# A cross network on 32 looked-up fields: one more split item per tile, by VectorE, and a new order of each tile's slot

## The edit

Item (1, 2) of layer 1 is now split too, with its difference by VectorE: twelve split items per tile, five of them by VectorE. The order of the slot is changed: (1, 4) stands before (2, 0), and (1, 6) and (1, 7) one place earlier. ScalarE copies looked-up rows and repeats fields after (2, 1) instead of (0, 0), takes x after (1, 7), keeps layer 0 after (1, 5). VectorE's sums stand elsewhere (`ADD_LAST_AFTER`, `SUM_KEPT_AFTER`, `SUM_LAST_AFTER`), GpSimd's tail is after (1, 3), and its eight lookups are distributed otherwise among its seven items. The order of the first loads of tile 1 and 2 is changed, and `spare` is dropped for a part of `kept`.

```diff
--- before.py
+++ after.py
@@ -77,8 +77,8 @@
 
 
 TAIL = (0, -1)
-SLOT = [(1, 0), (1, 1), (1, 2), (1, 3), (2, 0), (2, 1), (1, 4), (2, 2), (0, 0), TAIL, (1, 5),
-        (0, 1), (2, 3), (2, 4), (1, 6), (2, 5), (1, 7), (2, 6), (2, 7)]
+SLOT = [(1, 0), (1, 1), (1, 2), (1, 3), (1, 4), (2, 0), (2, 1), (2, 2), (0, 0), TAIL, (1, 5),
+        (0, 1), (2, 3), (1, 6), (2, 4), (1, 7), (2, 5), (2, 6), (2, 7)]
 
 EARLY = {-1: [TAIL, (0, 0), (0, 1)],
          0: [(1, 0), (1, 1), (0, 0), (1, 2), TAIL, (1, 3), (0, 1), (1, 4), (1, 5), (1, 6), (1, 7)]}
@@ -91,22 +91,22 @@
 SPLIT = (BY_POOL, BY_DVE)
 RING = (4, 4, 2)
 BY_POOL_ITEMS = [(1, 3), (2, 1), (2, 2), (2, 3), (1, 6), (2, 5), (2, 7)]
-BY_DVE_ITEMS = [(2, 0), (1, 5), (2, 4), (2, 6)]
-SPLIT1 = [(1, 3), (1, 5), (1, 6)]
+BY_DVE_ITEMS = [(1, 2), (2, 0), (1, 5), (2, 4), (2, 6)]
+SPLIT1 = [(1, 2), (1, 3), (1, 5), (1, 6)]
 LAST_BY_DVE = [(2, 2), (2, 5), (2, 7)]
 
-FOUR_AFTER, X_AFTER, SQUARES_AFTER = (0, 0), (1, 6), (2, 7)
-H0_AFTER, H1_AFTER, KEPT0_AFTER, KEPT1_AFTER = (2, 5), (2, 7), (2, 2), (2, 7)
-
-ADD_LAST_AFTER = (2, 1)
-SUM_KEPT_AFTER = (2, 2)
-SUM_LAST_AFTER = (2, 6)
+FOUR_AFTER, X_AFTER, SQUARES_AFTER = (2, 1), (1, 7), (2, 7)
+H0_AFTER, H1_AFTER, KEPT0_AFTER, KEPT1_AFTER = (2, 5), (2, 7), (1, 5), (2, 7)
+
+ADD_LAST_AFTER = (1, 4)
+SUM_KEPT_AFTER, SUM_KEPT_AT_END = (1, 3), (2, 3)
+SUM_LAST_AFTER = (2, 7)
 LOW_BEHIND = 2
 KEPT = 4
 
-SPLIT_TAIL_AFTER = (2, 2)
-LOOKUPS_AFTER = ((0, 0, 4, 0, 0, 1, 3),
-                 (1, 2, 0, 0, 0, 2, 3))
+SPLIT_TAIL_AFTER = (1, 3)
+LOOKUPS_AFTER = ((0, 2, 0, 1, 1, 2, 2),
+                 (1, 0, 3, 1, 0, 1, 2))
 
 
 def kind_of(item, last):
@@ -251,7 +251,6 @@
         xrows = sb("xrows", [XROWS, COLS])
 
         shifted, shifted_at = sb_at("shifted", [P, GROUP, COLS])
-        _, spare_at = sb_at("spare", [P, COLS])
         spread, spread_at = zip(*[sb_at(f"spread{p}", [P, CHUNKS, COLS]) for p in range(2)])
         prod = [sb(f"prod{r}", [P, ITEM, COLS]) for r in range(RING[WHOLE])]
         tail, tail_at = sb_at("tail", [P, COLS])
@@ -268,7 +267,7 @@
             unsplit.append(raw)
             low[BY_POOL].append(over(f"low{BY_POOL}{r}", [P, ITEM, COLS], F32R, raw_at))
 
-        kept = sb("kept", [P, KEPT, COLS])
+        kept, kept_at = sb_at("kept", [P, KEPT, COLS])
         acc_last = sb("acc_last", [P, COLS])
         z_kept, z_kept_at = sb_at("z_kept", [P, batch])
         z_last, z_last_at = sb_at("z_last", [P, batch])
@@ -278,7 +277,7 @@
 
         z_low = [over("z_kept_low", [P, batch], F32R, z_kept_at), over("z_last_low", [P, batch], F32R, z_last_at)]
         z_high = [[over("z_high00", [P, TOP1], F32R, tail_at), over("z_high01", [P, TOP1], F32R, tail_high_at)],
-                  [over("z_high10", [P, TOP1], F32R, tail_parts_at), over("z_high11", [P, TOP1], F32R, spare_at)]]
+                  [over("z_high10", [P, TOP1], F32R, tail_parts_at), over("z_high11", [P, TOP1], F32R, kept_at + COLS * BYTES)]]
         WT = [P, 2 * TOP1]
         wt1 = over("wt1", WT, F32, shifted_at)
         wt1_low = over("wt1_low", WT, F32R, shifted_at)
@@ -464,12 +463,12 @@
 
             sp.wait_ge(s_first, 2 * len(FIRST_ORDER))
             sp.wait_ge(s_xcols, 16 * 2)
-            load_spread((0, 1), 0)
+            for g in range(2):
+                load_spread((0, 1), g)
             store_x((0, 2))
-            load_spread((0, 1), 1)
+            load_spread((0, 1), 2)
             load_shifted((0, 2))
-            for g in range(2, GROUPS):
-                load_spread((0, 1), g)
+            load_spread((0, 1), 3)
             for g in range(GROUPS - 1):
                 load_spread((0, 2), g)
             with sp.Fori(0, BLOCKS - 1) as i:
@@ -1303,7 +1302,7 @@
                             waiting = None
                     if plan.kind(s, item) == BY_DVE:
                         waiting, behind = item, 0
-                    if item == ((2, 0) if last else SUM_KEPT_AFTER) and s[1] > START and s[1] % TILES_PER_BLOCK == 0:
+                    if item == (SUM_KEPT_AT_END if last else SUM_KEPT_AFTER) and s[1] > START and s[1] % TILES_PER_BLOCK == 0:
                         sum_kept(after(s, -1))
                     if item == ((2, 0) if last else ADD_LAST_AFTER) and s[1] >= START:
                         add_last(after(s, -2))
```

## The computation

```python
def _cin_forward(x, Ws, bs):            # x: 1024 x 32 fields x 16
    x0 = x
    h = x
    xs = []
    for i in range(n_layers):               # three layers of 128 outputs
        B, F, E = x0.shape
        G = h.shape[1]
        z = (x0[:, :, None, :] * h[:, None, :, :]).reshape(B, F * G, E)
        y = jax.nn.relu(jnp.einsum('oc,bce->boe', Ws[i], z) + bs[i][None, :, None])
        if i != n_layers - 1:
            half = y.shape[1] // 2
            x_keep, h = (y[:, :half, :], y[:, half:, :])
        else:
            x_keep, h = (y, y)
        xs.append(x_keep)
    return jnp.sum(jnp.concatenate(xs, axis=1), axis=2)

e = jnp.stack([tbl_0[ids[:, 0]], ..., tbl_31[ids[:, 31]]], axis=1)
z = _cin_forward(e, [W0, W1, W2], [b0, b1, b2])
h = jnp.concatenate([z, dense_ctx], axis=1)
h = jnp.maximum(h @ W_top1 + b_top1, 0.0)   # 272 x 512
h = jnp.maximum(h @ W_top2 + b_top2, 0.0)   # 512 x 256
y = h @ W_top3                              # 256 x 1
```

## The kernel as it stood

| | before |
|---|---|
| time, median of 3 runs | 1032.12 us (1030.26 to 1033.97) |
| profiled execution: time, span | 1030.72 us, 1028.9 us |
| granted TensorE clock, mean | 0.987 |
| TensorE busy (matmuls) | 978.2 us, 95% |
| VectorE busy | 903.3 us, 88% |
| GpSimd busy | 822.5 us, 80% |
| ScalarE busy | 617.3 us, 60% |
| DMA | 176.28 MB, mean 171 GB/s |

### Its profile

One profiled execution on the slowest core, in us unless ns is written; L12 is line 12 of the kernel. 1 busy time (PEld: TensorE's weight loads), 2 busy tenths in 40 slices (PEclk: granted clock), 3 DMA queues, 4 the chain that ended last, 5 costly groups with the idle time before them and its releaser, 6 DMA issues.

```text
span 1028.9 us, 12263 instructions
## 1 busy us (share of the span) xinstructions
PE 978.2 (95%) x3517; PEld 642.1 (62%) x3517; DVE 903.3 (88%) x821; ACT 617.3 (60%) x758; POOL 822.5 (80%) x527
## 2 busy tenths in 40 slices
PE   3887999999989999999999999998999999999988
PEld 3843666666656666666666666665666666666565
DVE  4355999998997999998999999998899899999882
ACT  2154666666655666665657676675557676675553
POOL 7677889898969989898998989897988866666640
PEclk9998999999999999999999999999999999999999
DMA  8099888799988888798989989898879989799000
GB/s 163 6 206 205 196 195 188 165 204 198 202 176 179 184 191 190 160 202 192 203 174 200 202 179 199 178 200 182 184 161 196 204 180 201 175 204 227 2 0 1
DMA packets 42869, 176.28 MB, mean 171 GB/s; under 512 B 15522, under 2 KB 20130, under 8 KB 22372
## 3 DMA queue, kind: packets, MB, share of 16 engines
q1 hardware_dynamic: 34660, 173.96, 77.2%
q0 software_dynamic: 8192, 2.11, 2.1%
HBM read 172.89 MB, written 3.15 MB: 171 GB/s over the span
## 4 chain that ended last, share of the span: by engine, by line
POOL 32%; PE 31%; issue 19%; DMA 8%; DVE 6%; ACT 3%; SPq 2%; POOLq 0%; DVEq 0%; ACTq 0%
POOL low L528 18%; POOL looked_up L518 12%; PE y L667 12%; PE y L676 10%; PE y L693 5%; DMA looked_up<-in_tbl,ids_now 4%; DMA spread<-xcols 2%; POOL tail_parts L537 2%; PE xT L624 2%; DVE unsplit L1211 1%; DMA xcols<-xrows 1%; DVE low L1219 1%; SPq L450 1%; DVE prod L1211 1%; PE xT L636 0%
## 5 line engine op out<-in xcount | busy, mean ns | idle before, releaser
L528 POOL TENSOR_TENSOR low<-unsplit,high 128x1024 fp32r<-128x1024 f32 x224 | 534.9, 2401 | 85.5 <-ACT high L905 83.8
L905 ACT CAST high<-unsplit 128x1024 fp32r<-128x1024 f32 x224 | 235.1, 1049 | 156.0 <-DVE unsplit L1211 150.2
L518 POOL DMA_INDIRECT looked_up<-in_tbl,ids_now x256 | 245.9, 960 | 79.7 <-issue 71.7
L667 PE MATMUL y<-prod,w1T 128*128 128x512 f32 x640 | 294.3, 598 | 3.2 <-ACT kept L894 2.2
L1211 DVE TENSOR_TENSOR unsplit<-spread,h 128x1024 f32<-128x1024 f32 x224 | 268.8, 1212 | 4.1 <-DMA spread<-xcols 2.8
L676 PE MATMUL y<-high,w2T_high 128*128 128x512 f32 x512 | 204.6, 400 | 5.4 <-DVE acc_last L1244 3.6
L693 PE MATMUL y<-low,w2T_high 128*128 128x512 f32 x512 | 194.0, 469 | 15.1 <-POOL low L528 10.2
L676 PE MATMUL y<-high,w2T_low 128*128 128x512 f32 x512 | 203.8, 398 | 0.0
L1211 DVE TENSOR_TENSOR prod<-spread,h 128x1024 f32<-128x1024 f32 x160 | 188.7, 1211 | 16.1 <-DMA spread<-xcols 10.9
L667 PEld LDWEIGHTS y<-prod,w1T 128*128 128x128 f32 x640 | 122.2, 191 | 122.1 <-issue 109.0
L1219 DVE TENSOR_TENSOR low<-pair,high 128x1024 fp32r<-128x1024 f32 x128 | 155.9, 1218 | 38.7 <-ACT high L905 38.7
(11 more groups left out here) (149 smaller groups left out, 683.6 us busy)
## 6 DMA issues: line engine op xcount, KB each, us to landing
spread<-xcols SPq DMA_DIRECT2D x128, 1024.0 KB, 8.8
shifted<-xcols SPq DMA_DIRECT2D x120, 256.0 KB
looked_up<-in_tbl,ids_now POOLq DMA_INDIRECT x256
xcols<-xrows SPq DMA_DIRECT2D x32, 96.0 KB, 6.5
spread<-in_L_rec_W SPq DMA_DIRECT2D x3, 512.0 KB, 6.9
spread<-in_L_rec_W SPq DMA_DIRECT2D x1, 1024.0 KB, 11.2
wt<-in_W_top SPq DMA_DIRECT2D x2, 512.0 KB, 9.3
spread<-in_L_rec_W SPq DMA_DIRECT2D x2, 224.0 KB, 8.9
```

Source lines behind the costliest of these rows:

```text
L518: pool.indirect_dma_start(out=looked_up[:, f, :], out_offset=None, in_=tables[f][:, :], in_offset=bass.IndirectOffsetOnAxis(ap=ids_now[:, ...
L528: pool.tensor_tensor(low[kind][r][:, :, :], unsplit[r][:, :, :], high[kind][r][:, :, :].bitcast(F32), ALU.subtract).then_inc(s_low[kind], 1)
L667: last = pe.matmul(y[:, :], w, z[:, c, :], start=(n == 0 and c == 0), stop=(item == plan.finisher(s, layer) and c == ITEM - 1))
L905: act.copy(high[kind][r][:, :, :], source[:, :, :]).then_inc(s_high[kind], 1)
```

## Forecast, written ahead of the run

TensorE was taken to set the steady pace at 28.1 us a slot, then nearly level with VectorE (27.8 and 27.7). Terms: -10 split, +4 mutual waits, -3 lookups, +3 block boundaries = -6 us, giving 1026 us, range 1014 to 1038.

## Timing with the edit

Run time stayed within half a per cent, up by 0.22%.

| | before | after |
|---|---|---|
| time, median | 1031.9 us (1029.67 to 1034.02, 42 runs) | 1034.14 us (1030.54 to 1037.45, 42 runs) |
| ratio, 95% interval | | 1.0022 (1.0015 to 1.0029) |
| profiled execution: span | 1028.9 us | 1032.5 us |
| TensorE busy | 978.2 us | 970.7 us |
| VectorE busy | 903.3 us | 941.1 us |

The kernel is slower by 0.22%: 2.2 us, where 6 us less had been forecast. TensorE was spared 7.5 us of busy time and VectorE given 37.8 us.

The account below looks back on a forecast made before the run.

Parts of the forecast that it names:

- The rest of the change: Beyond the split: separate lookups save 3 us, earlier block-boundary copies and lookups cost 3 us, first loads and last sum nothing.
- TensorE saves 0.31 us a slot, 10 us in all: Twelfth split item on TensorE: four records taking 1.72 us become six taking 1.41 us, 10 us in 32 tiles.
- VectorE rises from 26.5 to 27.7 us a slot: Steady slots: one more subtraction of 1.22 us brings VectorE to 27.7 us, against TensorE's new 27.8 us.
- The loss in the waits of level engines: Steady slots: TensorE and VectorE, nearly level, wait on each other and lose a third to half the gain, 4 us.
- The moved copy of the looked-up rows costs 3 us: Seven block boundaries: GpSimd waits some 2.3 us more at each, 16 us, mostly hidden by buffered items; 3 us lost.
- Lookups that stand apart save 3 us: Steady part: separate lookups and the second layer's first item one place later save some TensorE waits, 3 us in all.
- The new order of the first loads is nothing: Start of the kernel: the reordered first loads, like the last sum, were taken as nothing.
- The strongest way to the other side: Block boundaries: ScalarE and GpSimd waits not hidden, VectorE cannot catch up; 16 us lost against 6 gained, 1042 us.
- The rival that GpSimd sets the pace: Follow-up runs' rival: GpSimd sets the pace, held up at the block boundary by lookups beginning earlier; no chance given.

## Looking back

### Why the prediction was wrong

The forecast was 1026 us and "faster"; measured were 1034.1 us against 1031.9. The main cause: the twelfth split item, which was to gain 10 us and keep 6 of them, costs 10.0 us on the new order (1034.1 with it, 1024.1 without), because it fills VectorE, for the larger part at least: with half of its subtraction left out the kernel took 1028.5 us, 5.6 of the 10.0 us less. The rest of the change, forecast to come to nothing, gains 7.8 us (1031.9 to 1024.1), and is itself a sum of larger terms: the new order of the first loads gains, and the new place of ScalarE's copy and GpSimd's first lookups at the block boundary costs.

1. **TensorE saves 0.31 us a slot, 10 us in all.** The work is saved: its busy time fell from 978.2 to 970.7 us. It is worth nothing, since TensorE does not set the pace of the changed kernel. With a further 0.47 us a slot taken from TensorE alone, the changed kernel took 1037.3 us, no less than 1034.1.

2. **VectorE rises from 26.5 to 27.7 us a slot and stays just below TensorE's 27.8.** This is the step that failed. The rise was right (one subtraction, 1.13 us apart in the trace), the base was too low. It came from busy time divided by records in a window and multiplied by 23.5 records a slot, and the records of a stretch do not make up whole slots. By the measured length of a block (four slots, 112.90 us before and 115.31 us after) it is 0.957 (114.8 of 120 us, 540 to 660 us) of 28.2, or 27.0 us a slot before, and 0.9755 (117.06 of 120 us) of 28.8, or 28.1 us, after. That is all but TensorE's whole slot before, 28.2 us: even without a single wait the split could have gained only 0.1 us a slot, by this estimate some 4 us in all and not 10. With half of the new subtraction left out VectorE has 27.6 us of work a slot (115.12 of 120 us, of 28.8), which is where the forecast had put it, and then the kernel took 1028.5 us, 2.5 us from the forecast. The loss in the waits of level engines, taken as 4 of 10 us, was then mis-sized too: it was the whole 10 and 10 more. Of the 2.4 us by which a block grew, the split brought 1.0 and the new order 1.4: without the split a block takes 114.30 us. The Trainium skill ("Perfetto Trace Analysis", section "Identifying the Most-Contended Engine") says that occupancy is a fair measure of how close VectorE is to its limit, but not for TensorE. The runs agree: TensorE shows 94% busy after and the kernel gains nothing from less work for it; VectorE shows 91%, and there the kernel gains 5.6 us.

3. **The moved copy of the looked-up rows costs 3 us.** The mechanism was named, as GpSimd's extra wait, and then mis-sized, and it acts mostly elsewhere. With that copy back at its old place and the first lookups of a block one item later, the changed kernel took 1025.9 us: the term is 8.3 us. GpSimd's waits there are 9.7 us in all, 6.8 us more than before where 16 more were forecast, and 1.1 us less work for it in every slot brought only 3.5 us. ScalarE stands some 3.4 us before the landing lookups, and the casts behind them in its order come late to VectorE (1.37 us) and TensorE (1.24 us). The stall itself was no shorter before the change (3.83 us; VectorE then waited 3.74 us). But TensorE did not notice it, whereas now a cast that it needs stands behind the copy. That VectorE's 5 us to spare per block hid the stall before is not what the runs show: without the split VectorE again has that slack (idle 6.3 of 120 us), and in the new order TensorE still waits 0.62 us behind the copy and a block is 1.4 us longer than before. So the new order costs at this place even where VectorE is not full. How much of the 1.4 us is this wait, and whether it is dearer with VectorE full, was not tried, and the copy and the lookups were moved together. The same page of the Trainium skill ("Perfetto Trace Analysis", section "Tensor Engine Instruction (MATMUL, LD_WEIGHTS)") states that ScalarE, VectorE and GpSimd take their instructions strictly in order. The trace agrees: VectorE had written the product by 584.8 us, and its cast, which stands behind that copy, started at 589.9 us.

4. **Lookups that stand apart save 3 us.** About right in direction, too small: the two longest slots of the steady part exceeded their like by 11.3 us in all before, both behind a long gap of GpSimd ahead of a lookup, and by 4.4 us after. The two profiles with the old distribution have two such gaps each, of 5.2 to 7.0 us; the seven with the lookups apart have one each, of 2.4 to 4.6 us. That the distribution is what shortens them was not tried by itself, and what the gaps are the profile does not say.

5. **The new order of the first loads is nothing.** This term was put at nothing without a reason, and it is the largest gain measured: with the old order back the changed kernel took 1041.5 us, 7.4 us more (in the new order of slots; in the old one it was not tried). In the old order all but one of the loads of tile 1 stand in a queue behind a store that waits for ScalarE, and VectorE waited 14.0 us for two of them, against 5.5.

6. **The strongest way to the other side, 1042 us by boundary waits that VectorE cannot make up**, had the right place, and came to half its size (8.3 of 16 us); the start paid for most of it (7.4 us). That it is VectorE's lack of slack that lets the waits through is not shown (point 3).

The rival that GpSimd sets the pace, which the chain of waits suggests (48% GpSimd after), fell: with half of one of GpSimd's subtractions left out of each slot, some 36 us of work, the kernel took 1030.6 us, 3.5 us less, and without the split, which gives GpSimd nothing to do, it took 1024.1 us.

Open: relieving VectorE alone of 17 us (half of one subtraction left out per tile) brought 5.6 us, and TensorE was then busy 117 to 118 of 120 us in most stretches. So the two engines are close to level, and neither sets the pace alone. Whether the same relief with the boundary mended brings more was not tried, nor was the boundary mended without the split. The split also gives ScalarE one cast more per slot, some 1 us; that this plays no part in the 10 us was not tried. The split on the old order cost 33 us; how much of that is the longer gaps of GpSimd and how much the order itself is not settled.

### What to carry to other kernels

Before work is moved from the fullest engine to the next, get the next one's work per round from its busy share times the measured length of a round (the distance of an operation that occurs once), and add the new work: if it comes to the old round, nothing can be gained. List the stalls that occur once per block as well, and ask which work stands behind each in the order of its engine: slack on another engine did not hide the one here. A bundle that ends level can hold large terms of either sign: here -7.4 us of first loads, +8.3 us of a copy and two lookups moved, and +10.0 us of the split.

### What the runs showed that was not expected

- The same edit cost 33 us in one order of items and 10 us in another (1065.3 against 1031.9 us, 1034.1 against 1024.1), for the same 1.13 us of VectorE per slot, about 36 us in all.
- Less work for TensorE (two passes a slot) made the kernel 3 us slower, not level, and its start 2.6 us longer.
- Relieving any one engine of work gave back a third of it at most (VectorE 5.6 of 17 us, GpSimd 3.5 of 36, TensorE none of 15), while moving one copy and two lookups, with no work saved, gave 8.3 us.
- GpSimd's differences took 2.40 us in both kernels (2401 and 2403 ns), while VectorE went from 88 to 91% busy: no sign that the two slow each other here.
- A lookup costs GpSimd 0.96 us and a gap of 0.16 us behind a subtraction, but 0.30 us behind another lookup; so lookups that stand apart are cheaper by 0.14 us each.
